# A graph attention layer: q rows in one load of 128 partitions, the block diagonal made on the other operand

### What does this kernel compute?

```python
def layer(x, src_idx, dst_idx, edge_attr, Wq, bq, Wk, bk, We, be, Wv, bv):
    Q_h = (x @ Wq + bq).reshape(N, H, D)
    K_h = (x @ Wk + bk).reshape(N, H, D)
    V_h = (x @ Wv + bv).reshape(N, H, D)
    E = (edge_attr @ We + be).reshape(-1, H, D)
    score = K_h[src_idx] * Q_h[dst_idx] / sqrt(D) * E
    score = exp(clip(score.sum(-1, keepdims=True), -5.0, 5.0))
    msg = V_h[src_idx] * score
    wV = segment_sum(msg, dst_idx, num_segments=N)
    Z = segment_sum(score, dst_idx, num_segments=N)
    return (wV / (Z + 1e-06)).reshape(N, H * D)

out = layernorm(x + layer(...), axis=-1)
```

### What was edited?

The zeros move from the q rows to the turned one-hot matrix. One DMA, whose source is repeated four times, puts the window's 32 rows on all 128 partitions (`q_rows`), where four DMAs filled the four blocks of `q_diag`. `hot_t` becomes four matrices of 128 x 128 for a group, with tile j's 32 rows in place and zeros elsewhere; four ScalarE copies of 32 partitions fill them. Each of the four tiles has three products of its own (one for each bf16 part), of 128 x 128 by 128 x 96. The clearing at the start changes with it.

```diff
--- before.py
+++ after.py
@@ -119,10 +119,10 @@
         idx = [sb(f"idx{s}", [P, GROUP_TILES], int32) for s in range(KV_SLOTS)]
         kv = [sb(f"kv{s}", [P, GROUP_TILES, 2 * DIM]) for s in range(KV_SLOTS)]
         edge = [sb(f"edge{s}", [DIM + 1, GROUP]) for s in range(SLOTS)]
-        q_diag = [sb(f"q_diag{s}", [P, GROUP_TILES, Q_PARTS, DIM], bf16) for s in range(SLOTS)]
+        q_rows = [sb(f"q_rows{s}", [P, Q_PARTS, DIM], bf16) for s in range(SLOTS)]
         hot = [sb(f"hot{s}", [P, GROUP_TILES, WINDOW]) for s in range(SLOTS)]
         hot_bf = [sb(f"hot_bf{b}", [P, GROUP_TILES, WINDOW], bf16) for b in range(2)]
-        hot_t = [sb(f"hot_t{b}", [P, TILE], bf16) for b in range(2)]
+        hot_t = [sb(f"hot_t{b}", [P, GROUP_TILES, TILE], bf16) for b in range(2)]
         prod = sb("prod", [P, GROUP_TILES, DIM])
         score = sb("score", [P, GROUP_TILES * HEADS])
         clipped = [sb(f"clipped{b}", [P, GROUP_TILES, HEADS]) for b in range(2)]
@@ -367,9 +367,9 @@
                                  edge_tiles[bass.ds(g, 1)].rearrange("a d n -> (a d) n")
                                  ).then_inc(edge_ready[s], 16)
                     start = sp.value_load(start_i[0:1, bass.ds(g, 1)], min_val=0, max_val=LAST_WINDOW)
-                    for j in range(GROUP_TILES):
-                        sp.dma_start(q_diag[s][j * WINDOW:(j + 1) * WINDOW, j, :, :].rearrange("p k d -> p (k d)"),
-                                     q_table[bass.ds(start, WINDOW), :]).then_inc(q_ready[s], 16)
+                    sp.dma_start(q_rows[s][:, :, :].rearrange("p k d -> p (k d)"),
+                                 q_table[bass.ds(start, WINDOW), :].unsqueeze(0)
+                                 .to_broadcast([GROUP_TILES, WINDOW, Q_PARTS * DIM])).then_inc(q_ready[s], 16)
 
                 all_groups(sp, step, -3, GROUPS - 1)
                 store_piece(GROUPS // KV_SLOTS)
@@ -529,8 +529,8 @@
                     dve.sem_inc(high_ready, 1)
                     link(nc.vector.tensor_copy(start_f[0:1, :], base_f[0:1, :]))
                     link(nc.vector.tensor_copy(start_i[0:1, :], start_f[0:1, :]))
-                if c >= CHUNKS - SLOTS:
-                    nc.vector.memset(q_diag[c - (CHUNKS - SLOTS)][:, :, :, :], 0.0)
+                if c in (4, 5):
+                    nc.vector.memset(hot_t[c - 4][:, :, :], 0.0)
                 if c == 8:
                     dve.wait_ge(high_all_ready, 1)
                     nc.vector.tensor_copy(high_i[:, :], high[:, 1:2]).then_inc(passes_ready, 1)
@@ -781,7 +781,10 @@
                         act.wait_ge(hot_ps_ready, done(p, i, u, 2))
                         if exists(i, u):
                             act.wait_ge(q_ps_ready, done(p, i, u))
-                        nc.scalar.copy(hot_t[b][:, :], hot_ps[b]).then_inc(hot_t_ready, 1)
+                        for j in range(GROUP_TILES):
+                            last = nc.scalar.copy(hot_t[b][j * WINDOW:(j + 1) * WINDOW, j, :],
+                                                  hot_ps[b][j * WINDOW:(j + 1) * WINDOW, :])
+                        last.then_inc(hot_t_ready, 1)
                     if has_piece(i) and u == PIECE_U + 3:
                         act.wait_ge(mean_var_ready, piece_done(p, i))
                         deviation(piece_buffers, PIECE_PARTITIONS).then_inc(std_ready, 1)
@@ -882,12 +885,13 @@
                     if exists(i, u, 1):
 
                         pe.wait_ge(hot_t_ready, done(p, i, u, 1))
-                        pe.wait_ge(q_ready[s1], 64 * slot_uses(p, i, u, 1))
+                        pe.wait_ge(q_ready[s1], 16 * slot_uses(p, i, u, 1))
                         if exists(i, u, -1):
                             pe.wait_ge(kq_done, done(p, i, u, -1))
-                        for k in range(Q_PARTS):
-                            last = nc.tensor.matmul(q_ps[b1].rearrange("p (t d) -> p t d", d=DIM), hot_t[b1][:, :],
-                                                    q_diag[s1][:, :, k, :], start=(k == 0), stop=(k == Q_PARTS - 1))
+                        for j in range(GROUP_TILES):
+                            for k in range(Q_PARTS):
+                                last = nc.tensor.matmul(q_ps[b1][:, j * DIM:(j + 1) * DIM], hot_t[b1][:, j, :],
+                                                        q_rows[s1][:, k, :], start=(k == 0), stop=(k == Q_PARTS - 1))
                         last.then_inc(q_ps_ready, 1)
                     if exists(i, u, -1):
```

### What did one profiled run look like?

One profiled execution on the slowest core, in us unless ns is written; L12 is line 12 of the kernel. 1 busy time (PEld: TensorE's weight loads), 2 busy tenths in 40 slices (PEclk: granted clock), 3 DMA queues, 4 the chain that ended last, 5 costly groups with the idle time before them and its releaser, 6 DMA issues.

```text
span 2066.7 us, 41216 instructions
## 1 busy us (share of the span) xinstructions
PE 1808.5 (88%) x8322; PEld 1588.6 (77%) x8322; DVE 1269.7 (61%) x3692; ACT 362.6 (18%) x1369; POOL 1541.5 (75%) x1623
## 2 busy tenths in 40 slices
PE   6999988888888888888888888888888888888886
PEld 5799977777777777777777777777777777777775
DVE  6567766566666656666655666665666666566565
ACT  4211111111111111111111111111111111111111
POOL 5677777777777777777777777777777777777775
PEclk9655555555555555555555555555555555555555
DMA  6655554444444445444444544444444444444453
GB/s 209 190 146 142 147 137 134 135 135 136 134 133 136 133 135 137 136 132 134 136 134 134 137 135 132 137 134 134 136 136 135 135 135 133 134 138 135 133 134 83
DMA packets 210711, 284.30 MB, mean 138 GB/s; under 512 B 59083, under 2 KB 142422, under 8 KB 210678
## 3 DMA queue, kind: packets, MB, share of 16 engines
q0 software_dynamic: 76864, 157.00, 28.2%
q1 hardware_dynamic: 133814, 126.94, 21.3%
HBM read 272.70 MB, written 11.00 MB: 137 GB/s over the span
## 4 chain that ended last, share of the span: by engine, by line
POOL 62%; issue 22%; DMA 6%; DVE 5%; PE 3%; POOLq 1%; DVEq 1%; ACT 0%; SPq 0%; ACTq 0%
POOL kv L437 61%; DMA kv<-kv_table,idx 5%; DVE score L667 1%; DVE msg L619 1%; PE banks L901 1%; PE banks L871 1%; DVEq L658 1%; DVE prod L637 1%; DMA q_table<-q_parts 1%; DVE hot_bf L590 1%; POOLq L435 0%; POOLq L446 0%; PE banks L821 0%; PE banks L889 0%; DVE prod L652 0%
## 5 line engine op out<-in xcount | busy, mean ns | idle before, releaser
L437 POOL DMA_INDIRECT kv<-kv_table,idx x1580 | 1505.1, 953 | 487.0 <-issue 422.1
L871 PE MATMUL banks<-w_all,edge 97*128 97x96 f32 x3224 | 801.7, 430 | 164.0 <-DVE prod L652 161.9
L871 PEld LDWEIGHTS banks<-w_all,edge 97*128 97x128 f32 x3224 | 722.8, 329 | 195.7 <-issue 170.9
L901 PEld LDWEIGHTS banks<-hot,msg 128*104 128x104 f32 x3224 | 652.8, 293 | 101.6 <-issue 91.9
L901 PE MATMUL banks<-hot,msg 128*104 128x32 f32 x3224 | 597.0, 349 | 10.6 <-DVE msg L619 6.0
L637 DVE TENSOR_TENSOR prod<-kv,banks 128x384 f32<-128x384 f32 x395 | 218.4, 553 | 548.3 <-DMA kv<-kv_table,idx 546.1
L889 PE MATMUL banks<-q_diag,hot_t 128*128 128x384 bf16 x1209 | 468.9, 526 | 0.9
L792 ACT ACTIVATE msg<-clipped 128x32 f32<-128x32 f32 x403 | 92.4, 229 | 1191.3 <-DVE clipped L681 1175.5
L652 DVE TENSOR_TENSOR prod<-prod,banks 128x384 f32<-128x384 f32 x403 | 221.6, 550 | 10.6
L889 PEld LDWEIGHTS banks<-q_diag,hot_t 128*128 128x128 bf16 x1209 | 161.2, 149 | 77.1 <-issue 73.6
L667 DVE TENSOR_REDUCE score<-prod 128x32 f32<-128x384 f32 x403 | 219.8, 545 | 0.1
(11 more groups left out here) (79 smaller groups left out, 396.9 us busy)
## 6 DMA issues: line engine op xcount, KB each, us to landing
edge<-in_edge_tiles SPq DMA_DIRECT2D x403, 192.0 KB
q_diag<-q_table SPq DMA_DIRECT2D x1612, 18.0 KB
kv<-kv_table,idx POOLq DMA_INDIRECT x1580
kv_table<-kv_stage SPq DMA_DIRECT2D x10, 480.0 KB, 2.9
q_table<-q_parts SPq DMA_DIRECT2D x10, 360.0 KB, 3.7
x_buf<-in_x_tiles SPq DMA_DIRECT2D x10, 240.0 KB, 3.5
x_res<-in_x_nodes SPq DMA_DIRECT2D x32, 71.2 KB
out_nodes<-normed SPq DMA_DIRECT2D x32, 71.2 KB
```

The lines of the kernel that those rows point to most:

```text
L437: nc.gpsimd.indirect_dma_start(out=kv[s][:, j, :], out_offset=None, in_=kv_table, in_offset=bass.IndirectOffsetOnAxis(ap=idx[s][:, j:j + 1 ...
L871: last = nc.tensor.matmul(e_ps[b1][:, j * DIM:(j + 1) * DIM], edge[s1][:, j * TILE:(j + 1) * TILE], w_edge, start=True, stop=True)
L901: last = nc.tensor.matmul(sum_ps[b1], msg[b1][:, j, :], hot[slot(u, -1)][:, j, :], start=(j == 0), stop=(j == GROUP_TILES - 1))
```

### How long did it take before?

| | before |
|---|---|
| time, median of 3 (lowest to highest) | 2068.59 us (2067.42 to 2071.81) |
| the profiled execution's own time | 2068.49 us |
| its span | 2066.7 us |
| TensorE busy | 1808.5 us (88%) |
| GpSimd busy | 1541.5 us (75%) |
| VectorE busy | 1269.7 us (61%) |
| ScalarE busy | 362.6 us (18%) |
| granted clock of TensorE, mean | 0.513 of full speed |
| chain that ended last | GpSimd 62%, issue 22%, DMA 6%, VectorE 5%, TensorE 3% |

### What happened to the run time?

The kernel now needs 0.59% more time.

| | before | after |
|---|---|---|
| time, median of 5 (lowest to highest) | 2068.59 us (2065.75 to 2071.81) | 2081.39 us (2080.13 to 2082.1) |
| ratio to before, 95% interval | | 1.0059 (1.0049 to 1.007) |
| the profiled execution's own time, its span | 2068.49 us, 2066.7 us | 2081.39 us, 2079.6 us |
| GpSimd busy in the 1580 gathers of line 437 | 1505.1 us | 1516.8 us |
| ScalarE busy | 362.6 us | 669.7 us |

The account below looks back on a forecast made before the run. The prediction took GpSimd's gathers to bound the kernel, hid nearly all of TensorE's added time, and added about 9 us for a longer backlog: 2068.6 + 9 = 2077 us, range 2065 to 2115.

Parts of the forecast that it names:

- GpSimd bounds the kernel in its main stretch, about 5.05 us a group: Main stretch: 1580 gathers of mean 953 ns, 0.31 us idle before each, so four take about 5.05 us.
- Twelve bf16 weight loads pace the products at 0.11 us each, so TensorE gains 0.4 us a group: TensorE's q products: twelve take about 1.35 us instead of 0.96, lengthening a group from 4.15 to 4.55 us, nearly all hidden.
- The backlog closes three times more slowly, 300 to 400 us more of longer gathers, +8 to +10 us: Early stretch where TensorE works off a backlog: it lasts longer, with gathers 2.5% longer, adding 8 to 10 us on GpSimd.
- the 0.2 us a group for the turning of finished nodes: TensorE's pieces, an estimate added to 4.55 us a group after the change, giving near 4.75, still under GpSimd's pace.
- gathers run longer while VectorE isn't in step with them (978 against 946 ns): GpSimd gathers during the backlog against later ones: 32 ns more each, 5 us in 200 us, or 2.5%.
- Fewer q loads save SyncE's queue time, which no one waits for: SyncE's issue of q loads: fewer loads shorten its queue time, with no gain in kernel time since nothing waits for it.
- ScalarE has room: ScalarE gains three copies a group of at most 0.27 us and has room for them.
- If the loads hide wholly, about 2067 us: Strongest opposing case: weight loads hide behind 80 ns streams, nothing lengthens, and the saved start leaves about 2067 us.
- The dropped clears save under 1 us at the start: Kernel start: no longer clearing q_diag saves under 1 us.

### Why was the prediction right in its numbers and wrong in its cause?

The prediction said 2077 us, in a range of 2065 to 2115 us, slower with a chance of 0.62. The time was 2081.39 us, 12.8 us over before where 8.4 were forecast. The sign and about the size came out, by a mechanism that isn't the one that was forecast, so that they did is luck.

**The main cause** of the 12.8 us is the source of the new q load. Its slowest dimension has 4 steps (four copies of 32 rows). With the load alone put into the kernel before, the kernel took 2090.93 us against 2073.06 us; with the rest of the change kept and four loads put back it took 2071.02 us, as before. One load with the same repeated rows but 32 as the slowest dimension took 2070.73 us against 2071.94 us, and one with different rows but 4 as the slowest took 2089.3 us. The packets tell the two kinds apart: 12 more a load in the fast kind (114470 against 109634 over 403 loads), all of 4 bytes. That a DMA issued from SyncE runs on k engines, the largest k up to 16 that divides the slowest dimensions of both sides, and that only these post a packet for the semaphore, is what the Trainium skill states in "DMA: Bandwidth & Descriptors", section "Why a DMA increments its semaphore by 16 and not by 1"; by it this load ran on 4 engines and the fast kinds on 16. The trace agrees to the packet: 16 - 4 = 12 a load, and four loads on 16 against one on 4 would be 60 more a group, as in 133814 - 109634 = 403 x 60. It also shows the four: of the 16 packets of 4 bytes that follow the rows of a group's last gather, the first came 2.00 us after its start before and after, the twelfth at 2.21 and 2.29 us, but the last four at 2.23 to 2.33 us before and at 2.43 to 2.61 us after. VectorE's product on the gathered rows starts behind the last of them, at 2.68 us before and 2.97 us after. That the four late ones are those that had the q load is read from their number; the packet records don't name the engine.

**What it does.** The gathered k and v land later: VectorE's product on them starts at a mean of 2.97 us instead of 2.68 us after the start of a group's last gather. VectorE waits for them in every group, so all its work shifts, and its msg product (v times the scores), with both inputs in SBUF, more often runs when the next gather starts. Such a gather waits until the product is through: 0.12 us behind the product's start it took 1.25 us and not 0.95, and all 104 gathers that started 0.05 to 0.40 us behind one ended 0.81 to 0.82 us after the product's end. There were 43 such meetings before and 152 after between 260 and 2000 us, worth 3.1 and 17.7 us. When one input of the product was taken from PSUM, with the landing as late at 3.01 us, gathers at the same places took 0.948 us and the kernel 2062.28 us against 2072.3 us. So the meeting costs, and not the late landing. That the later landing is what brings the meetings about is read from the traces: wherever it was 2.97 to 3.12 us and the product had both inputs in SBUF there were 152 to 199 of them, wherever it was 2.68 to 2.72 us there were 43 to 72; no run moved VectorE's work by itself. The Trainium skill, "SBUF — State Buffer", section "Who interferes with whom", says that a VectorE instruction with two SBUF inputs contends with a GpSimd one that reads SBUF, and the trace agrees (1.063 us for met gathers, 0.947 us for others). The same section infers that such a product leaves descriptor generation alone. Which part of a gather was held up here the traces don't tell; its span on GpSimd as a whole grew with the product.

Step by step:

- "GpSimd bounds the kernel in its main stretch, about 5.05 us a group": right. From 300 to 1900 us the cycle was 5.014 us before and 5.057 us after; 0.043 us a group is 14 us over some 320 groups. Up to 300 us the kernel after had lost nothing: at 281 us its gathers were 0.9 us ahead.
- "Twelve bf16 weight loads pace the products at 0.11 us each, so TensorE gains 0.4 us a group": wrong, and this is the step that failed. The twelve took 0.97 us and the three 0.96, 0.081 us each at a granted clock of 0.50 (the 1.2 GHz level). That is the time of 96 streamed columns by the three products before (three of 384 columns in 0.96 us); the loads hid behind them. The pace of the f32 products, 0.18 us with 32 columns, didn't carry over to bf16.
- "The backlog closes three times more slowly, 300 to 400 us more of longer gathers, +8 to +10 us": wrong with it. A group on the backlog took 4.24 us instead of 4.15, and the backlog ended at about 257 us in both. The added gather time came after that, where from 300 to 1900 us 1266 gathers were done in the time of 1277. The sum was also uneven in itself: the 0.2 us a group for the turning of finished nodes was added to the kernel after alone, and from 100 to 250 us the mean group, with that work in it, took 4.17 us before and 4.26 us after, only 0.02 us over a group without.
- The observation beneath it, that gathers run longer while VectorE isn't in step with them (978 against 946 ns), was right, and was a first sight of the same meetings: between 100 and 260 us, 4.4 us of what gathers of the kernel before took over 0.946 us apiece fell to gathers met by an msg product. What it meant, that anything which moves VectorE's work against GpSimd's changes the length of gathers, was not drawn.
- "Fewer q loads save SyncE's queue time, which no one waits for": true of the issue, and it stopped there. What the load did to others' transfers was put at nothing without a reason, and that is where the 12.8 us came from.
- "ScalarE has room": right. With the four copies and twelve products kept and four loads put back, the kernel took 2071.02 us against 2073.06 us, and with one copy and the one load it was still 0.9% slower than before.
- "If the loads hide wholly, about 2067 us": the weight loads did hide, and with four q loads put back the kernel was indeed as fast as before (ratio 0.9992). With the one q load it wasn't.
- "The dropped clears save under 1 us at the start": not seen. The first gather started at 67.69 us, 1.36 us later than before.

### What carries over to other kernels?

When loads are merged with a broadcast source, look at the slowest dimension of both sides: put the rows outermost and the copies inside (32 and 128 steps were harmless here, 4 were not), and compare the packet counts of the queue. When GpSimd issues the gathers that bound a kernel, look at what VectorE runs at their start: operations with both inputs in SBUF lengthen them, and one that read an input from PSUM did not. A change with no work on the critical path can still cost time through the phase between two engines.

### What did the runs show of the hardware?

- A gather is held up by a product with two SBUF inputs that is running about 0.13 us after the gather's start. It then ended 0.82 us after the product's end (product at 1120.55 for 0.55 us, gather from 1120.67 to 1121.92; between 0.813 and 0.823 us for all 104 gathers of the kernel after that started 0.05 to 0.40 us behind an msg product). With one of VectorE's products that have an input in PSUM, or its reduce, running at that place, no gather took more than 0.96 us before or after.
- One load of 72 KB on 128 partitions with 4 as the slowest dimension of its source delayed four of the 16 packets of 4 bytes that follow a gather's rows, the last of them from 2.33 to 2.61 us after the gather's start; with 32 or 128 the last came at 2.38 and 2.35 us.
- bf16 products of 128 x 128 by 128 x 96, each with a load of its own, ran at 0.081 us apiece at the 1.2 GHz level (12 in 0.97 us).
- A load issued from SyncE with 4 as the slowest dimension of its source took 0.618 us to issue, with 32 it took 0.549 us, and with 128 contiguous rows 0.357 us (medians). The issue time wasn't what decided: 0.549 us went with the fast kernel.
